# Attention of eight batches: side work placed in other slots, the input normalised a batch earlier, and no loops over batches

### Which function is being tuned?

```python
def block(x, Wq, Wk, Wv, ffn):                       # x: (8, 512, 256), 16 heads of 16
    h = layernorm(x)
    q, k = rope(h @ Wq.T), rope(h @ Wk.T)            # the angle depends on the batch's number
    v = h @ Wv.T
    w = softmax(q @ k.T / sqrt(16))                  # (8, 16, 512, 512)
    x = x + layernorm(w @ v)
    # 4096 tokens; each goes to one expert of 8: argmax(tokens @ centroids.T)
    f = layernorm(x)
    y = f + relu(ln_e(f) @ W1[e].T + b1[e]) @ W2[e].T + b2[e]
    a = sigmoid(dot(f, centroids[e]))
    return x + layernorm(a * y + (1 - a) * f)
```

### What was edited?

Each side job gets another slot and step: projections go in chunks with a step or more between them, on the other one of the two `misc` banks, and the jobs of ScalarE and VectorE that take them up move along. The input is loaded at the start of a batch for the batch after next, its statistics are taken in slots 11 and 12, and it is normalised in slot 15 and on GpSimd behind it, instead of during the next batch. At the start of the kernel the second input's statistics are taken ahead of the first row maxima, and its load is issued between the two halves of the stack. All batches of attention are written out on every engine; the loop over the experts' slots stays. What is computed is the same.

```diff
@@ -60,9 +60,19 @@
 
 VALUES_AT = 2
 
-PART2_AT = ((4, 1), (4, 2))
-
-REST_AT = ((3, 2), (4, 0), (6, 3), (7, 1))
+PART_AT = ((3, 0), (4, 1), (7, 0), (8, 1))
+REST_AT = ((3, 1), (4, 2), (7, 1), (8, 2))
+PART2_AT = ((3, 3), (5, 0))
+ATTN_NORMED_AT = ((8, 2), (8, 3), (9, 0), (9, 1))
+X_NORMED_AT = ((15, 0), (15, 1))
+MAX_AT = ((1, 0), (5, 2), (9, 2), (13, 2))
+MAX_REST_AT = ((1, 1), (5, 3), (9, 3), (13, 3))
+INV_AT = ((1, 2), (5, 0), (9, 0), (13, 0))
+ATTN_AT = ((1, 3), (5, 1), (9, 1), (13, 1))
+OUT_BANK = (0, 1, 1, 1)
+MAX_BANK = (1, 0, 0, 0)
+X1_STATS_AT = ((10, 1), (10, 2), (10, 3), (11, 0))
+X_STATS_AT = ((11, 2), (11, 3), (12, 0), (12, 1))
 AHEAD = 4
 LOOPED = (SLOTS - AHEAD) // RING * RING
 PEELED = SLOTS - LOOPED
...
         def sp_batch(sp, b, par, first=False, last=False):
+            if b + 2 < BATCHES:
+                sp_load_x(sp, b + 2)
...
             if not last:
                 sp_stack(sp, b + 1, 1 - par, 0)
-            if not isinstance(b, int) or b + 2 < BATCHES:
-                sp_load_x(sp, b + 2)
...
-            for half in range(2):
-                sp_stack(sp, 0, 0, half, (0,))
+            sp_stack(sp, 0, 0, 0, (0,))
             sp_load_x(sp, 1)
+            sp_stack(sp, 0, 0, 1, (0,))
             sp_max_rows(sp, 0, 0, 0)
-            sp_batch(sp, 0, 0, first=True)
-            sp_batch(sp, 1, 1)
-            with sp.Fori(0, 2) as r:
-                sp_batch(sp, r * 2 + 2, 0)
-                sp_batch(sp, r * 2 + 3, 1)
-            sp_batch(sp, 6, 0)
-            sp_batch(sp, 7, 1, last=True)
+            for b in range(BATCHES):
+                sp_batch(sp, b, b % 2, first=(b == 0), last=(b == BATCHES - 1))
@@ -420,7 +425,7 @@
 
         def pe_normed_t(c):
             for t in range(TILES):
-                last = nc.tensor.transpose(misc[c][:, t * P:(t + 1) * P], x_in[:, t, c * P:(c + 1) * P], ident)
+                last = nc.tensor.transpose(misc[1 - c][:, t * P:(t + 1) * P], x_in[:, t, c * P:(c + 1) * P], ident)
             last.then_inc(s_nT_ps, 1)
@@ -532,99 +537,106 @@
         def pe_jobs(pe, b, par, s, c, first, last):
 
             at = (s, c)
-            if at == (0, 2):
-
-                pe_max_job(pe, b, 1, 0)
-            if at == (1, 0) and not first:
-                wait(pe, s_attn, 4 * b - 2)
-                pe_out_job(pe, 4 * b - 2, 1)
-            if at == (1, 3) and not last:
+            if at == (0, 0) and not last:
                 pe.wait_ge(s_normed, TILES * (b + 2))
+                if first:
+                    pe.wait_ge(s_v, 1)
+                else:
+                    pe.wait_ge(s_attn, 4 * b - 2)
+                pe_normed_t(0)
+            if at == (0, 2) and not last:
+                pe.wait_ge(s_mrest, 4 * b + 1)
+                if b > 1:
+                    pe.wait_ge(s_scores, b - 1)
+                pe_normed_t(1)
+            if at == (0, 3):
+                if last:
+                    pe.wait_ge(s_attn, 4 * b - 2)
+                else:
+                    pe.wait_ge(s_nT, 2 * (b + 1) + 1)
+                pe_max_job(pe, b, 1, 1)
+            if at == (1, 1) and not first:
+                if last:
+                    pe.wait_ge(s_scores, b - 1)
+                else:
+                    pe.wait_ge(s_nT, 2 * (b + 1) + 2)
+                pe_out_job(pe, 4 * b - 2, 0)
+            if at == (2, 0) and not last:
+                pe.wait_ge(s_nT, 2 * (b + 1) + 2)
                 pe.wait_ge(s_mrest, 4 * b + 2)
-                pe_normed_t(0)
-            if at == (2, 1) and not last:
-                if first:
-                    pe.wait_ge(s_v, 2)
-                else:
+                pe_project(1, wq, 0, (0,))
+            if at == (2, 3) and not last:
+                pe_project(1, wq, 0, (1,))
+            if at == (3, 1) and not last:
+                if not first:
                     pe.wait_ge(s_attn, 4 * b - 1)
-                pe_normed_t(1)
-            if at == (2, 3) and not last:
-                pe.wait_ge(s_nT, 2 * (b + 1) + 1)
-                pe_project(0, wq, 0, (0,))
-            if at == (3, 0) and not last:
-                pe.wait_ge(s_nT, 2 * (b + 1) + 2)
-                pe_project(0, wq, 0, (1,))
-            if at == (3, 1) and not last:
-                pe_project(1, wk, 0, (0,))
-            if at == (3, 2) and not last:
-                pe_project(1, wk, 0, (1,))
-            if at == (4, 2):
+                pe_project(0, wk, 0, (0,))
+            if at == (4, 0) and not last:
+                pe_project(0, wk, 0, (1,))
+            if at == (4, 2) and not first:
                 if last:
                     pe.wait_ge(s_mrest, 4 * b + 2)
                 else:
                     pe.wait_ge(s_rest, 4 * (b + 1) + 1)
-                pe_max_job(pe, b, 2, 0)
-            if at == (5, 0) and not first:
+                pe_out_job(pe, 4 * b - 1, 1)
+            if at == (5, 1):
                 if last:
                     pe.wait_ge(s_attn, 4 * b - 1)
                 else:
                     pe.wait_ge(s_rest, 4 * (b + 1) + 2)
-                pe_out_job(pe, 4 * b - 1, 1)
+                pe_max_job(pe, b, 2, 0)
             if at == (6, 0) and not last:
-                pe.wait_ge(s_mrest, 4 * b + 3)
-                pe_project(0, wq, 1, (0,))
-            if at == (6, 1) and not last:
-                pe_project(0, wq, 1, (1,))
-            if at == (6, 2) and not last:
                 if first:
-                    pe.wait_ge(s_rest, 6)
+                    pe.wait_ge(s_rest, 5)
                 else:
                     pe.wait_ge(s_attn, 4 * b)
-                pe_project(1, wk, 1, (0,))
+                pe_project(1, wq, 1, (0,))
             if at == (6, 3) and not last:
-                pe_project(1, wk, 1, (1,))
-            if at == (7, 2) and not last:
-                pe.wait_ge(s_rest, 4 * (b + 1) + 3)
-                pe_values(0, 0, (0,))
-            if at == (7, 3) and not last:
-                pe_values(0, 0, (1,))
+                pe_project(1, wq, 1, (1,))
+            if at == (7, 1) and not last:
+                pe.wait_ge(s_mrest, 4 * b + 3)
+                pe_project(0, wk, 1, (0,))
+            if at == (8, 0) and not last:
+                pe_project(0, wk, 1, (1,))
             if at == (8, 2):
                 if last:
                     pe.wait_ge(s_attn, 4 * b)
                 else:
-                    pe.wait_ge(s_rest, 4 * (b + 1) + 4)
-                pe_max_job(pe, b, 3, 1)
-            if at == (9, 0):
+                    pe.wait_ge(s_rest, 4 * (b + 1) + 3)
+                pe_out_job(pe, 4 * b, 1)
+            if at == (9, 1):
                 if last:
                     pe.wait_ge(s_mrest, 4 * b + 3)
...
-            pe.wait_ge(s_mrest, 1)
-            for s in range(16):
-                pe_slot(pe, 0, 0, s, first=True)
-            pe.wait_ge(s_mrest, 5)
-            with pe.Fori(0, 3) as r:
-                for k in range(2):
-                    for s in range(16):
-                        pe_slot(pe, r * 2 + 1 + k, 1 - k, s)
-            for s in range(16):
-                pe_slot(pe, 7, 1, s, last=True)
+            for b in range(BATCHES):
+                for s in range(16):
+                    pe_slot(pe, b, b % 2, s, first=(b == 0), last=(b == BATCHES - 1))
@@ -832,24 +837,23 @@
             if s % 4 == 0 and c == 0 and not (first and s < 8):
                 act_out(act, 4 * b + s // 4 - 2)
             if not last:
-                if at in ((0, 2), (1, 1)):
-                    act_normed(act, b + 1, s)
-                if at in ((2, 0), (2, 2)):
+                if at in ((0, 1), (0, 3)):
                     act_normed_t(act, b + 1, c // 2)
-                if at in ((3, 1), (3, 3), (6, 2), (7, 0)):
-                    job = {(3, 1): 0, (3, 3): 1, (6, 2): 2, (7, 0): 3}[at]
-                    act_part(act, b + 1, job, job % 2)
+                if at in PART_AT:
+                    job = PART_AT.index(at)
+                    act_part(act, b + 1, job, 1 - job % 2)
                 if at in PART2_AT:
                     act_part2(act, b + 1, PART2_AT.index(at))
-                if at in ((8, 1), (10, 2)):
-                    pair = int(s == 10)
-                    act_values(act, b + 1, 1 - par, pair, pair)
+                if at in ((11, 0), (12, 1)):
+                    act_values(act, b + 1, 1 - par, s - 11, 12 - s)
+            if b + 2 < BATCHES and at in X_NORMED_AT:
+                act_normed(act, b + 2, X_NORMED_AT.index(at))
             if not first:
-                if at in ((7, 2), (7, 3), (8, 2), (8, 3)):
-                    act_attn_normed(act, b - 1, 1 - par, 2 * (s - 7) + c - 2)
-                if at in ((14, 0), (14, 2)):
+                if at in ATTN_NORMED_AT:
+                    act_attn_normed(act, b - 1, 1 - par, ATTN_NORMED_AT.index(at))
+                if at in ((14, 1), (14, 3)):
                     act_feats_t(act, b - 1, c // 2)
-                if at == (15, 1):
+                if at == (15, 2):
```

(205 more changed lines are left out.)

### What does the profiler show before the change?

How to read it: one execution, slowest core, us unless ns; L and a number is a source line. 1 busy time by engine, 2 the same in 40 slices (tenths; PEclk the granted TensorE clock), 3 DMA queues, 4 the chain that set the end, 5 groups by cost and what they waited for, 6 DMA issues and landing times.

```text
span 909.0 us, 16858 instructions
## 1 busy us (share of the span) xinstructions
PE 815.5 (90%) x4714; PEld 468.7 (52%) x4715; DVE 584.0 (64%) x1483; ACT 495.7 (55%) x1141; POOL 341.2 (38%) x521
## 2 busy tenths in 40 slices
PE   4599999999899999899999987239999999999994
PEld 2123333334334333333433322129999999999993
DVE  1487778877777877778878751564555555555542
ACT  3136767676666766667767775114444444444441
POOL 2122025324413414415334050133555555555532
PEclk9659999999999999999999999559999999999997
DMA  3504115124223132232231445154666656666640
GB/s 95 138 2 128 38 40 147 64 56 117 72 60 105 70 94 70 71 95 69 71 100 40 163 172 223 48 202 142 231 223 220 214 210 213 210 227 220 227 138 0
DMA packets 62210, 114.18 MB, mean 126 GB/s; under 512 B 9727, under 2 KB 48387, under 8 KB 56003
## 3 DMA queue, kind: packets, MB, share of 16 engines
q1 hardware_dynamic: 55433, 97.57, 33.3%
q0 software_dynamic: 4992, 14.43, 4.3%
q10 hardware_dynamic: 1728, 1.57, 0.8%
HBM read 75.39 MB, written 13.50 MB: 98 GB/s over the span
## 4 chain that ended last, share of the span: by engine, by line
PE 75%; DVE 9%; ACT 5%; issue 4%; DMA 3%; POOL 1%; SPq 1%; ACTq 0%; POOLq 0%; DVEq 0%
PE score_bank L648 12%; PE value_bank L487 12%; PE score_bank L473 10%; PE keyed_bank L480 10%; PE value_bank L657 7%; PE keyed_bank L657 7%; PE misc L428 5%; DVE row_max L995 5%; PE keyed_bank L648 4%; PE misc L437 3%; ACT store L826 3%; DMA store<-parts 2%; PE misc L447 1%; DVE stats L947 1%; PE misc L637 1%
## 5 line engine op out<-in xcount | busy, mean ns | idle before, releaser
L995 DVE TENSOR_REDUCE row_max<-score_bank 128x1 f32<-128x512 f32 x512 | 333.3, 682 | 108.4 <-PE score_bank L473 104.9
L826 ACT ACTIVATE store<-keyed_bank 128x512 f32<-128x512 f32 x512 | 291.5, 603 | 171.9 <-PE keyed_bank L480 165.5
L473 PE MATMUL score_bank<-store 96*128 96x512 bf16 x512 | 205.0, 403 | 15.3 <-DMA store<-parts 8.6
L480 PE MATMUL keyed_bank<-store 99*128 99x512 bf16 x512 | 197.2, 387 | 13.0 <-ACT store L826 11.4
L876 ACT ACTIVATE rows<-score_bank,values 128x128 f32<-128x128 f32 x236 | 67.4, 368 | 146.0 <-PE score_bank L648 146.0
L473 PEld LDWEIGHTS score_bank<-store 96*128 96x128 bf16 x512 | 50.4, 99 | 175.6 <-DVE row_max L995 126.9
L487 PE MATMUL value_bank<-store,values 128*32 128x512 f32 x1024 | 135.8, 604 | 0.1
L648 PEld LDWEIGHTS score_bank<-attn,store 128*128 128x128 f32 x944 | 112.6, 194 | 1.9
L648 PE MATMUL score_bank<-attn,store 128*128 128x128 f32 x944 | 112.7, 277 | 0.0
L480 PEld LDWEIGHTS keyed_bank<-store 99*128 99x128 bf16 x512 | 49.9, 98 | 94.0 <-ACT store L826 73.6
L1292 POOL TENSOR_TENSOR parts<-rest,parts 128x512 bf16<-128x512 f32 x32 | 36.7, 1156 | 106.9 <-ACT parts L790 105.7
(11 more groups left out here) (127 smaller groups left out, 922.3 us busy)
## 6 DMA issues: line engine op xcount, KB each, us to landing
store<-w1t SPq DMA_DIRECT2D x39, 1024.0 KB, 4.8
store<-parts SPq DMA_DIRECT2D x180, 128.0 KB, 2.4
rows_dram<-rows SPq DMA_DIRECT2D x8, 1024.0 KB, 4.6
store<-w2t SPq DMA_DIRECT2D x8, 1024.0 KB, 6.8
values<-pack SPq DMA_DIRECT2D x39, 134.0 KB, 2.1
x_in<-x SPq DMA_DIRECT2D x8, 512.0 KB, 4.3
x_res<-x SPq DMA_DIRECT2D x8, 512.0 KB, 3.5
store<-parts ACTq DMA_DIRECT2D x12, 128.0 KB, 4.6
```

The costliest lines, as they stand in the source:

```text
L473: nc.tensor.matmul(score_bank[bank][:], QS[0:STACK, par, head, t * P:(t + 1) * P], KS[0:STACK, par, head, :], start=True, stop=True).then_ ...
L480: nc.tensor.matmul(keyed_bank[i % 2][:], KS[0:FULL, par, head, t * P:(t + 1) * P], QS[0:FULL, par, head, :], start=True, stop=True).then_i ...
L826: nc.scalar.activation(probs[:, g % 2, j, c, :], keyed_bank[i % 2][:], ACT.Exp).then_inc(s_exp, 1)
L995: nc.vector.reduce_max(row_max[:, k, i:i + 1], score_bank[score_place(i)[0]][:], AX).then_inc(s_rowmax, 1)
```

### How long did it take before?

| | before |
|---|---|
| time, median of 3 runs | 911.57 us (910.78 to 915.87) |
| profiled execution, its own time | 910.88 us |
| its span | 909.0 us |
| TensorE busy | 815.5 us (90%) |
| VectorE busy | 584.0 us (64%) |
| ScalarE busy | 495.7 us (55%) |
| GpSimd busy | 341.2 us (38%) |

### Did it help?

Run time went down by 1.6%.

| | before | after |
|---|---|---|
| median | 912.03 us (910.78 to 915.87, 4 runs) | 897.57 us (896.70 to 899.44, 4 runs) |
| ratio to before, 95% interval | | 0.9838 (0.9810 to 0.9867) |
| span of the profiled execution | 909.0 us | 896.9 us |

The account below looks back on a forecast made before the run. The prediction took the order of work on TensorE to bound the kernel in attention. Savings of 8 (loops), 1 (start) and 13 us (spread side work) made 22 us, giving 889 us, range 870 to 905 us.

Parts of the forecast that it names:

- 8 for the loops: Attention's loops over batches: two jumps back of TensorE go, 2 x 3.9 = 8 us saved.
- 1 for the start: Start of the kernel: the second input's statistics leave the chain, 1.3 us saved.
- 13 for the spread side work: Attention: projections spread out and input normalised beforehand return 2 of 6 us in each of seven batches, less some: 13 us.
- one long batch: Attention before: the 67.2 us batch, holding a jump back of TensorE's and ScalarE's loops, priced at about 4 us.
- 57 us a batch: Attention: TensorE's own work per batch, estimated from instruction spacing, against 63.3 us in the trace.
- the other 6 us: Attention: time per batch said to be lost to VectorE and ScalarE running late.
- Its own terms (28, 16, 10 and 5 us): TensorE per batch: 128 matmuls 28 us, 16 value sums below 16, projections 10, transposes and expert scores some 5.

### Why was the prediction right in direction and where it was too large?

The main cause of the gain is the loops over batches that are gone, and of them ScalarE's. With all loops written out and every job in its old place the kernel took 903.7 us against 912.0 us: 8.3 of the 14.5 us that the whole change brought. With ScalarE's loop alone written out it took 906.1 us; with TensorE's alone, 912.1 us, no change.

The forecast was 22 us: 8 for the loops, 1 for the start, 13 for the spread side work. The last term was too large by about 10 us; that 897.6 us still lies between 870 and 905 us is owed to the width of that range and to a start that gave more than was forecast.

- **The loops: 8 us were forecast and 8.3 us measured.** The forecast read the price, 4 us, from one long batch, and called it a jump of TensorE and ScalarE, in its sum of TensorE. It is ScalarE's: at the jump its next exp came 2.3 us late with nothing to wait for, the two key-major banks between it and TensorE were full, and TensorE stood for the same 2.3 us. One of the two jumps cost 4.05 us, since TensorE's granted clock was at its lower level, 1.2 GHz, for 3 us behind the gap; the other, 2.45 us late, cost 2.56 us. The batch with VectorE's single jump, which the forecast had not counted, was 1.5 us longer, though VectorE came 2.8 us late; that the three score banks took up the rest is likely and not shown. That two times 3.9 us came so near the sum of these three is luck. The Trainium skill, "Runtime: NRT & Kernel Launch", Instruction fetch mechanics, says that a taken branch whose target is not in the engine's small window of instructions has to fetch it before going on; the trace agrees as far as it goes, 2.3 to 2.5 us of "issue" at the jump and none where the batches are written out. The Trainium skill, "Advanced Engine Details and Errata", Control Flow Timing, gives about 0.1 us for a compare-and-branch; here a jump took more than 20 times that, and the measurement decides.

- **The start: 1.3 us were forecast and 3.2 us measured.** Taking the second input's statistics ahead of the row maxima, and normalising that input before the first batch, brought 903.7 to 900.5 us. The duration of the statistics, 1.3 us, was the smaller part: TensorE's granted clock was still at its lower level there, and with VectorE's statistics out of the way it rose about 5 us sooner (the run moved the load, the statistics and the normalisation together, so which of them did it is not shown). The first batch went from 62.3 to 59.5 us.

- **The spreading of the side work: 13 us were forecast and 2.9 us are left for it.** This is the term that was mis-sized; the 2.9 us are what the other two leave over (900.5 to 897.6 us), and hold the input normalised a batch earlier as well. The forecast put TensorE's own stream at 57 us a batch and took the other 6 us for time lost to VectorE and ScalarE, of which 2 us should come back. Its own terms (28, 16, 10 and 5 us) add up to 59 us. A value sum, priced at 0.99 us, costs nearer 1.1 us: in the chain of before it stands with 1.00 us, and the score matmul behind it with 0.32 instead of 0.22 us; over 16 of them that is another 1.8 us. So a batch needs about 61 us of TensorE, an estimate, and only some 2.5 us of its 63.3 us were lost, of which the new places returned 0.6 us. The waits that the traces list for TensorE's matmuls point the same way: between 110 and 505 us, a little over six batches, they were 4.5 us with the loops written out and the jobs in their old places, and 1.5 us after the change. In the first batch the new places brought 1.6 us more, and the last batch became 2.0 us longer.

Why so little came back, the slots of a middle batch show. They are read from the trace of the kernel with its loops out and the jobs in the old places, and of the changed one (us from key-major matmul to key-major matmul, four steps each):

```
slot      0    1    2    3    4    5    6    7    8    9   10   11   12   13   14   15    sum
old    3.28 3.72 4.14 5.43 3.76 3.30 6.29 4.78 3.28 3.73 4.58 3.22 3.28 3.72 3.29 3.64  63.43
new    3.84 3.69 4.57 3.71 4.43 3.16 4.57 3.70 4.15 3.59 4.57 3.71 4.26 3.05 3.72 4.10  62.83
```

The spreading did what it was meant to: slots 3 and 6 fell from 5.43 and 6.29 to 3.71 and 4.57 us. But a slot full of projections was not lost time; TensorE streamed through it without a gap, at 0.86 us a chunk. With the loops out and the jobs in the old places, slots 3 and 6 of the third batch (length, busy time of PE, PEld, DVE, ACT and POOL with instructions, the granted clock, DMA):

```profile
191.29:196.71 5.42, 5.42 (x23) 1.99 (x22) 2.97 (x5) 2.39 (x5) 0.00 (x0) 1.00 0.18 45
203.77:210.06 6.29, 6.29 (x26) 2.38 (x24) 5.27 (x15) 3.43 (x6) 1.67 (x4) 1.00 0.51 149
```

The same chunks and transposes now lengthen slots 0, 4, 8 and 12 by 0.6 to 1.0 us each. Spreading the jobs of TensorE, which was already the bound, moved its work and did not shorten it.

What the last batch lost stays open. TensorE's listed waits in it grew only from 3.8 to 4.5 us, which is 0.7 of the 2.0 us; the order of the jobs there is the first suspect.

### What carries over to other kernels?

Find out first how much the bounding engine really loses: add up its stream from the spacing of its instructions, and check the sum, since here 57 us in place of about 61 made 6 us to win out of some 2.5 us. A loop whose jump lies in the middle of a tight pipeline of several engines can cost all that an engine is late (ScalarE's 2.45 us cost 2.56 us), or a part of it (of VectorE's 2.8 us, 1.5 us), and a fall of TensorE's clock on top; look for "issue" waits that come once per turn, on every engine and not only on the one that is the bound. And what looks like one change, "spread out and unrolled", is best taken apart by writing out one engine's loop at a time.

### What was not expected of the hardware?

- A jump back left ScalarE without work for 2.3 to 2.5 us and VectorE for 2.6 to 2.9 us, while TensorE's and GpSimd's in the same program could not be seen at all: with ScalarE's loop gone, every middle batch but one took 63.41 to 63.43 us. In that one VectorE and SyncE jump; the wait in it is VectorE's, and SyncE's part was not taken apart.
- Whether the granted clock falls after such a gap is not the same from jump to jump: of two gaps of 2.32 and 2.45 us in one execution, the first was followed by 3 us at half speed (4.05 us in all) and the other was not (2.56 us). In a kernel that differed in TensorE's loop alone, it was the other way round (2.4 and 4.3 us).
- The traces point to the loading of instructions, and no run tested it further. In all seven such waits of ScalarE and VectorE (in the kernel before and in those with one loop written out) a packet of the instruction queue q14 starts 0.6 to 0.7 us after the engine's last instruction. The other instruction queue, q8, goes with TensorE's loop. In the kernel before, with ScalarE's loop alone written out, and with TensorE's alone, it carried (packets, MB, share of 16 engines' span):

```profile
q8 instruction: 18, 0.29, 0.1%
q8 instruction: 18, 0.29, 0.1%
q8 instruction: 28, 0.46, 0.2%
```

In the trace of before it moved nothing between 244 and 522 us, while TensorE's loop took its second and third turn: at its jumps TensorE seems to have had nothing to load.
